# Patch stage with one joined chain of GpSimd's small arithmetic per unit, and four pieces of the first feed-forward pass moved in their engines' programs

**Profiler page.** One profiled execution on the slowest core, in us unless ns is written; L12 is line 12 of the kernel. 1 busy time (PEld: TensorE's weight loads), 2 busy tenths in 40 slices (PEclk: granted clock), 3 DMA queues, 4 the chain that ended last, 5 costly groups with the idle time before them and its releaser, 6 DMA issues. The chain is left out here.

```text
span 3304.1 us, 94922 instructions
## 1 busy us (share of the span) xinstructions
PE 2859.4 (87%) x31229; PEld 2189.6 (66%) x31229; DVE 2298.8 (70%) x5357; ACT 1870.2 (57%) x3666; POOL 1478.1 (45%) x2213
## 2 busy tenths in 40 slices
PE   4777737999999999999999986888892999999998
PEld 4777724555555555555555545788882888888887
DVE  4666636777777777777777745656653777777776
ACT  3666615666666666666666655656661444444443
POOL 3666632333333344444444311466666344444444
PEclk8888858999999999999999998999996999999999
DMA  5444324555556566666666644434332343344343
GB/s 134 128 116 129 85 57 110 148 148 148 150 148 151 150 154 169 156 164 161 161 160 161 155 107 119 125 117 129 123 120 102 63 69 65 68 67 69 66 68 49
DMA packets 514473, 393.85 MB, mean 119 GB/s; under 512 B 222433, under 2 KB 487683, under 8 KB 514179
## 3 DMA queue, kind: packets, MB, share of 16 engines
q1 hardware_dynamic: 474146, 338.79, 39.4%
q0 software_dynamic: 38496, 46.38, 7.9%
q10 hardware_dynamic: 1536, 4.82, 0.6%
HBM read 232.59 MB, written 155.42 MB: 117 GB/s over the span
## 5 line engine op out<-in xcount | busy, mean ns | idle before, releaser
L657 DVE TENSOR_REDUCE a_mx<-a_mxp 98x4 f32<-98x784 f32 x768 | 746.4, 972 | 296.2 <-PE a_mxp L806 294.1
L533 ACT ACTIVATE a_pt<-a_st 98x784 f32<-98x784 f32 x768 | 631.6, 822 | 201.2 <-PE a_st L792 199.7
L1553 POOL DMA_INDIRECT out_dram<-f_yo,f_idg x202 | 330.2, 1635 | 420.4 <-DVE f_yo L1887 386.8
L479 POOL TENSOR_TENSOR a_cn<-a_ctxs,a_rec 128x392 f32<-128x392 f32 x192 | 189.7, 1016 | 523.8 <-DMA a_rec<-a_recip 523.8
L1627 ACT ACTIVATE f_hf<-f_bank,f_b1c 128x256 f32<-128x256 f32 x606 | 253.8, 472 | 236.7 <-PE f_bank L878 236.7
L868 PE MATMUL a_pr<-a_pf,a_cn 128*98 128x192 f32 x1536 | 331.9, 346 | 7.8 <-POOL a_cn L479 4.6
L821 PE MATMUL a_pv<-a_pt,a_vp 98*32 98x196 f32 x6144 | 337.5, 337 | 0.8 <-ACT a_ctxs L564 0.5
L806 PE MATMUL a_mxp<-a_kst,a_qst 48*128 48x196 f16 x3072 | 261.4, 248 | 61.7 <-DMA a_kst<-a_qk 42.2
L2043 PE MATMUL f_bank<-f_w2h,f_hh 128*128 x1212 | 298.9, 247 | 15.2 <-DVE f_hl L1871 14.0
L2044 PE MATMUL f_bank<-f_w2h,f_hl 128*128 x1212 | 298.2, 246 | 0.0
L2045 PE MATMUL f_bank<-f_w2l,f_hh 128*128 x1212 | 298.2, 246 | 0.0
(11 more groups left out here) (306 smaller groups left out, 7878.4 us busy)
## 6 DMA issues: line engine op xcount, KB each, us to landing
a_rec<-a_recip SPq DMA_DIRECT2D x256, 147.0 KB, 3.5
t_rows<-in_x_dram SPq DMA_DIRECT2D x84, 392.0 KB, 5.7
a_qst<-a_qk SPq DMA_DIRECT2D x256, 110.2 KB, 3.2
a_kst<-a_qk SPq DMA_DIRECT2D x256, 110.2 KB, 3.0
f_xg<-f_listed SPq DMA_DIRECT2D x101, 264.0 KB
a_qk<-a_qkh SPq DMA_DIRECT2D x128, 196.0 KB, 2.6
a_qk<-a_qkl SPq DMA_DIRECT2D x128, 98.0 KB, 2.7
a_qk<-a_qkh SPq DMA_DIRECT2D x128, 98.0 KB, 2.4
```

Of the source, the lines that this page charges most:

```text
L533: act.activation(pt[k % PT][:].rearrange("p j a t -> p j (a t)"), st_ps[0:half_t, :, 0:unit_t], ACT.Exp, scale=sm_scale).then_inc(exp_s, 1)
L657: dve.tensor_reduce(mx[:, a, :, 2 * p:2 * p + 2].rearrange("p q j -> p j q"), mx_ps[0:half_t, :, 0:unit_t].rearrange("p j (q t) -> p j q t ...
L1553: pool.indirect_dma_start(out, bass.IndirectOffsetOnAxis(ap=idg[i % 3][:, t:t + 1], axis=0), yo[i % 3][:, t, :], None, compute_op=ALU.add) ...
```

**Old kernel.**

| what | us |
|---|---|
| time, median of 3 executions | 3275.29 |
| lowest and highest of them | 3263.19, 3321.31 |
| the profiled execution's own time | 3305.81 |
| its span | 3304.1 |
| TensorE busy, share of the span | 2859.4, 87% |
| VectorE busy | 2298.8, 70% |
| ScalarE busy | 1870.2, 57% |
| GpSimd busy | 1478.1, 45% |

**Task.**

```python
# patch stage
x = x.reshape(B, c, h, P1, w, P2)
x = jnp.transpose(x, (0, 2, 4, 3, 5, 1)).reshape(B, h * w, P1 * P2 * c)
x = _layernorm(x, ln1_g, ln1_b)
x = jnp.einsum('bnd,de->bne', x, W) + b
x = _layernorm(x, ln2_g, ln2_b)
...
# first feed-forward pass: the dense layer, and the gates of the experts
x = x + jax.nn.gelu(x @ mlp_w1 + mlp_b1, approximate=False) @ mlp_w2 + mlp_b2
xm = _ln(x, ln2_g, ln2_b)
logits = xm @ gate_w.T + gate_b
topv, topi = jax.lax.top_k(logits, TOPK)
gates = jax.nn.softmax(topv, axis=-1)
```

**Change tried.** In the patch stage the scale and shift of A and of C lie in one tile of four columns and are worked out by one chain of four small operations per step; A runs three units ahead of C, not two; GpSimd does D before that chain, and SyncE issues the loads before the store. Six small column loads move from SyncE's queue to ScalarE's. In the first feed-forward pass the hidden layer's first part comes before the affine step (ScalarE), the low parts of the next tokens before the second part of the hidden layer (VectorE), and the transposes of the next tokens and the prefix sums (TensorE) move within the step.

```diff
@@ -933,37 +933,34 @@
         b2 = sb("b2", [R, dim], F32)
         rows = [sb(f"rows{i}", [R, chans, line], F32) for i in range(2)]
         stats = sb("stats", [R, 2, 2, 6], F32)
-        mv = [sb(f"mv{i}", [R, 2, 2], F32) for i in range(2)]
-        rstd = [sb(f"rstd{i}", [R, 2], F32) for i in range(2)]
-        shift = [sb(f"shift{i}", [R, 2], F32) for i in range(2)]
-        eps = sb("eps", [R, 2], F32)
-        minus_half = sb("minus_half", [R, 2], F32)
+        mv = [sb(f"mv{i}", [R, 4, 2], F32) for i in range(2)]
+        rstd = [sb(f"rstd{i}", [R, 4], F32) for i in range(3)]
+        shift = [sb(f"shift{i}", [R, 4], F32) for i in range(3)]
+        eps = sb("eps", [R, 4], F32)
+        minus_half = sb("minus_half", [R, 4], F32)
+        minus_one = sb("minus_one", [R, 4], F32)
         xn = [sb(f"xn{i}", [R, feats], F32) for i in range(2)]
         xh = [[sb(f"xh{i}{t}", [128, KT, R], F16) for t in range(2)] for i in range(2)]
         xl = [[sb(f"xl{i}{t}", [128, KT, R], F16) for t in range(2)] for i in range(2)]
         stats2 = sb("stats2", [R, 2, 6], F32)
-        mv2 = [sb(f"mv2_{i}", [R, 2, 2], F32) for i in range(2)]
         spacer = sb("spacer", [R, 1], F32)
-        minus_one = sb("minus_one", [R, 2], F32)
-        rstd2 = [sb(f"rstd2_{i}", [R, 2], F32) for i in range(2)]
-        shift2 = [sb(f"shift2_{i}", [R, 2], F32) for i in range(2)]
-        eps2 = sb("eps2", [R, 2], F32)
         yn = [sb(f"yn{i}", [R, 2, dim], F32) for i in range(YN)]
 
         turned = [ps(f"turned{i}", [128, 2, 512]) for i in range(2)]
         yp = [ps(f"yp{i}", [128, 512]) for i in range(2)]
 
-        consts, w_in, w_ok, bp_s = sem("consts"), sem("w_in"), sem("w_ok"), sem("bp_s")
+        consts, w_in, col_in, row_in, w_ok, bp_s = sem("consts"), sem("w_in"), sem("col_in"), sem("row_in"), sem("w_ok"), sem("bp_s")
         rows_in = [sem(f"rows_in{i}") for i in range(2)]
-        st_s, mv_s, rsqrt_s, sh_s = sem("st_s"), sem("mv_s"), sem("rsqrt_s"), sem("sh_s")
+        st_s, mv_s, norm_s = sem("st_s"), sem("mv_s"), sem("norm_s")
         xn_s, tr_s, xh_s, xl_s = sem("xn_s"), sem("tr_s"), sem("xh_s"), sem("xl_s")
-        yp_s, sh2_s, st2_s, mv2_s, rsqrt2_s, yn_s = (sem("yp_s"), sem("sh2_s"), sem("st2_s"), sem("mv2_s"), sem("rsqrt2_s"), sem("yn_s"))
+        yp_s, st2_s, mv2_s, yn_s = sem("yp_s"), sem("st2_s"), sem("mv2_s"), sem("yn_s")
         aff, out_s = sem("aff"), [sem(f"out_s{i}") for i in range(YN)]
 
-        LAG = {"A": 2, "B": 1, "C": 0, "D": -1}
+        LAG = {"A": 3, "B": 1, "C": 0, "D": -1}
+        FIRST, NORM = -3, 4
 
         def steps(body):
-            for s in range(-2, NU + 1):
+            for s in range(FIRST, NU + 1):
                 body(s, {k for k, lag in LAG.items() if 0 <= s + lag < NU})
 
         def patches(buf, col):
@@ -989,21 +986,10 @@
             for k in range(KT):
                 c, q = divmod(k, per)
                 sp.dma_start(wraw[:, k, :], w_view[c, q * 128:(q + 1) * 128, :]).then_inc(w_in, 16)
-            for col, vec in ((gcol, ln1_g), (bcol, ln1_b)):
-                for c in range(chans):
-                    v = vec.rearrange("(q p c) -> c p q", c=chans, p=128)[c]
-                    sp.dma_start(col[:, c * per:(c + 1) * per], v, allow_slow_non_contiguous=True).then_inc(w_in, 16)
             for t, vec in ((bias_row, bias), (g2, ln2_g), (b2, ln2_b)):
-                sp.dma_start(t[:], vec.partition_broadcast(R)).then_inc(w_in, 16)
+                sp.dma_start(t[:], vec.partition_broadcast(R)).then_inc(row_in, 16)
 
             def step(s, kinds):
-                if "D" in kinds:
-                    u = s - 1
-                    g, v = divmod(u, UPG)
-                    wait(sp, aff, 2 * (u + 1))
-                    to = out_rows[g // 2 * G_IMG:(g // 2 + 1) * G_IMG, g % 2 * G_ROWS:(g % 2 + 1) * G_ROWS, 2 * v:2 * v + 2]
-                    sp.dma_start(to.rearrange("i h x d -> i h (x d)"),
-                                 yn[u % YN][:].rearrange("r x d -> r (x d)")).then_inc(out_s[u % YN], 16)
                 if "B" in kinds:
                     u = s + 1
                     g, v = divmod(u, UPG)
@@ -1013,6 +999,13 @@
                             wait(sp, st_s, 4 * u)
                         for which in range(v * N_LOADS // 4, (v + 1) * N_LOADS // 4):
                             load(sp, g + 1, which)
+                if "D" in kinds:
+                    u = s - 1
+                    g, v = divmod(u, UPG)
+                    wait(sp, aff, 2 * (u + 1))
+                    to = out_rows[g // 2 * G_IMG:(g // 2 + 1) * G_IMG, g % 2 * G_ROWS:(g % 2 + 1) * G_ROWS, 2 * v:2 * v + 2]
+                    sp.dma_start(to.rearrange("i h x d -> i h (x d)"),
+                                 yn[u % YN][:].rearrange("r x d -> r (x d)")).then_inc(out_s[u % YN], 16)
 
             steps(step)
             for i in range(YN):
@@ -1022,10 +1015,10 @@
         def _(pool):
             pool.memset(ident[:], 0.0).then_inc(consts, 1)
             pool.memset(ones[:], 1.0).then_inc(consts, 1)
-            pool.memset(eps[:], EPS).then_inc(consts, 1)
+            pool.memset(eps[:, 0:2], EPS).then_inc(consts, 1)
             pool.memset(minus_half[:], -0.5).then_inc(consts, 1)
             pool.memset(minus_one[:], -1.0).then_inc(consts, 1)
-            pool.memset(eps2[:], EPS * WSCALE * WSCALE).then_inc(consts, 1)
+            pool.memset(eps[:, 2:4], EPS * WSCALE * WSCALE).then_inc(consts, 1)
             pool.memset(first_two[:], 0.0).then_inc(consts, 1)
             pool.memset(row_mask[:], 0.0).then_inc(consts, 1)
             pool.wait_ge(consts, 8)
@@ -1036,39 +1029,46 @@
             pool.affine_select(out=ident[:], in_=ident[:], compare_op=ALU.not_equal, fill=1.0, base=0,
                                pattern=[[-1, 128]], channel_multiplier=1).then_inc(consts, 1)
 
+            pool.wait_ge(row_in, 16 * 3)
+
             def step(s, kinds):
-                if "A" in kinds:
-                    u, b = s + 2, s % 2
-                    wait(pool, mv_s, 2 * (u + 1))
-                    wait(pool, xn_s, 2 * (u - 1))
-                    rsqrt(pool, rsqrt_s, u * RSQRT_OPS, mv[b][:, :, 1], rstd[b][:], eps[:], minus_half[:])
-                    wait(pool, rsqrt_s, RSQRT_OPS * (u + 1))
-                    pool.tensor_tensor(shift[b][:], mv[b][:, :, 0], rstd[b][:], ALU.mult).then_inc(sh_s, 1)
-                    wait(pool, sh_s, 2 * u + 1)
-                    pool.tensor_tensor(shift[b][:], shift[b][:], minus_one[:], ALU.mult).then_inc(sh_s, 1)
-                if "C" in kinds:
-                    u, b = s, s % 2
-                    wait(pool, mv2_s, 2 * (u + 1))
-                    wait(pool, yn_s, 2 * (u - 1))
-                    rsqrt(pool, rsqrt2_s, u * RSQRT_OPS, mv2[b][:, :, 1], rstd2[b][:], eps2[:], minus_half[:])
-                    wait(pool, rsqrt2_s, RSQRT_OPS * (u + 1))
-                    pool.tensor_tensor(shift2[b][:], mv2[b][:, :, 0], rstd2[b][:], ALU.mult).then_inc(sh2_s, 1)
-                    wait(pool, sh2_s, 2 * u + 1)
-                    pool.tensor_tensor(shift2[b][:], shift2[b][:], minus_one[:], ALU.mult).then_inc(sh2_s, 1)
                 if "D" in kinds:
                     u, b = s - 1, (s - 1) % YN
                     wait(pool, yn_s, 2 * (u + 1))
                     pool.tensor_tensor(yn[b][:], yn[b][:], g2[:].unsqueeze(1).to_broadcast([R, 2, dim]), ALU.mult).then_inc(aff, 1)
                     wait(pool, aff, 2 * u + 1)
                     pool.tensor_tensor(yn[b][:], yn[b][:], b2[:].unsqueeze(1).to_broadcast([R, 2, dim]), ALU.add).then_inc(aff, 1)
+                if "A" in kinds or "C" in kinds:
+                    at = NORM * (s - FIRST)
+                    cs = slice(0 if "A" in kinds else 2, 4 if "C" in kinds else 2)
+                    m, r, h = mv[s % 2], rstd[s % 3], shift[s % 3]
+                    if "A" in kinds:
+                        wait(pool, mv_s, 2 * (s + 4))
+                        wait(pool, xn_s, 2 * (s + 1))
+                    if "C" in kinds:
+                        wait(pool, mv2_s, 2 * (s + 1))
+                        wait(pool, yn_s, 2 * (s - 2))
+                    pool.tensor_tensor(r[:, cs], m[:, cs, 1], eps[:, cs], ALU.add).then_inc(norm_s, 1)
+                    pool.wait_ge(norm_s, at + 1)
+                    pool.tensor_tensor(r[:, cs], r[:, cs], minus_half[:, cs], ALU.pow).then_inc(norm_s, 1)
+                    pool.wait_ge(norm_s, at + 2)
+                    pool.tensor_tensor(h[:, cs], m[:, cs, 0], r[:, cs], ALU.mult).then_inc(norm_s, 1)
+                    pool.wait_ge(norm_s, at + 3)
+                    pool.tensor_tensor(h[:, cs], h[:, cs], minus_one[:, cs], ALU.mult).then_inc(norm_s, 1)
 
             steps(step)
 
         @block.scalar
         def _(act):
+            per = KT // chans
+            for col, vec in ((gcol, ln1_g), (bcol, ln1_b)):
+                for c in range(chans):
+                    v = vec.rearrange("(q p c) -> c p q", c=chans, p=128)[c]
```

(36 more changed lines are left out.)

**After the run.** Change in run time: -3.3%.

| what | before | after |
|---|---|---|
| time, median us | 3298.3 (4 executions, 3263.19 to 3344.27) | 3164.37 (4 executions, 3150.03 to 3170.06) |
| ratio of times, 95% interval | | 0.967 (0.961 to 0.974) |
| span of the profiled execution | 3304.1 | 3165.3 |
| TensorE busy | 2859.4, 87% | 2813.0, 89% |
| GpSimd busy | 1478.1, 45% | 1451.9, 46% |

A forecast was written before the change was run, and what follows sets the result against it. The prediction took a loop through GpSimd to bound the patch stage, with no engine full. Its sum was 3275 - 86 + 10 - 12 = 3187 us, between 3150 and 3240 us.

The forecast's parts named there:

- What bounds the patch stage: Patch stage: a loop through GpSimd bounds it, ScalarE waiting for the first shift and TensorE for ScalarE, 6.8 us a unit.
- The half of the small operations: Patch stage, GpSimd: halving the small operations, with A three units ahead, should remove TensorE's wait of 71.6 us.
- 5.2 us a unit instead of 6.8: Patch stage: each unit shortens from 6.8 to 5.2 us, which over 54 units gives 86 us.
- The clock: Patch stage, TensorE: the low clock behind each stall, 0.88 in the profile, goes with the stall; no separate time given.
- 10 us back for the loads and the longer start: Patch stage: 4.7 MB a group must land in five shorter steps and one start step is added, costing 10 us.
- 12 us for the feed-forward pass: First feed-forward pass: earlier low parts can take TensorE's wait, 24 us over 416 us; half counted, 12 us gained.
- The waits for the prefix sums: First feed-forward pass, TensorE: prefix waits of 3.3 us were called small and given no term.
- The one for the patch stage: Patch stage: 86 us gained from shorter units, against 10 us given back for loads and the added step.
- The other way out: Patch stage: second normalisation waits for the joined chain, unit stays at 6.8 us or above, 3290 us; within 2% had 0.23.

**Why the prediction was right in the sum, and which step of it failed.**

Forecast were 3187 us, between 3150 and 3240, and a kernel faster by over 2%; measured were 3164.37 us and a ratio of 0.967 (0.961 to 0.974). The measured gain has two causes. In the patch stage the first statistics are taken one unit earlier, which takes away the step's stall, and SyncE issues its loads ahead of its store, without which the loads stop the stage instead; in the first feed-forward pass four pieces moved in their engines' programs take away waits of TensorE, most of all the one for the low parts. With the patch stage alone changed the kernel took 3226.8 us, with the feed-forward pass alone 3196.9, and with both 3164.4; the kernel before took 3298.3 beside the changed one and 3279.1 beside the two others. The four moved pieces are worth 69 to 75 us of the pass. The patch stage is worth 90 us against the traced execution of before (498.2 to 408.3), but 48 us against a shorter 456.3 us that the same code took in another trace.

**What bounds the patch stage.** I said that a loop through GpSimd does: ScalarE waits for the first shift, which stands behind the second chain and the large operations of an earlier unit. That is what the runs show. With the first statistics taken three units ahead, and nothing else changed, TensorE's wait for ScalarE in the stage went to 1.0 us and the plain step to 4.97 us, with GpSimd's work the same. With the joined chain but the old lead of two units the step was 10.25 us and the time 3439.0.

**The half of the small operations.** I named first that the change halves GpSimd's small operations, and no run shows that this gives time. TensorE's stall went with the lead alone, with two chains on GpSimd. It may still have a part in the last 12 us of the stage, together with the large operations moved ahead of the chain.

**5.2 us a unit instead of 6.8.** The step measured 5.0 us on the mean. The estimate from VectorE's own 4.6 us of work a unit was near: it now works 89.7 us in 100.

**The clock.** I said that the low clock behind each stall goes with it. In the trace of before TensorE waited 2.86 us, then ran at half clock, 1.2 GHz: its 192-column matmuls started 0.16 us apart until 198.5 us, and from 198.7 us on 0.08 us apart, at full clock, 2.4 GHz:

```profile
193.91 1.95 PE L1180 MATMUL t_turned<-t_ident,t_xn 112*128 112x112 f32 x12 [2.86 <-ACT t_xn L1087]
195.66 0.37 PE L878 MATMUL t_yp<-t_wh,t_xh 128*112 128x192 f16 x1
195.82 0.37 PE L878 MATMUL t_yp<-t_wl,t_xh 128*112 128x192 f16 x1
...
198.77 0.24 PE L878 MATMUL t_yp<-t_wl,t_xh 128*112 128x192 f16 x1
198.85 0.24 PE L878 MATMUL t_yp<-t_wh,t_xl 128*112 128x192 f16 x1
```

The granted clock was 0.88 from 160 to 260 us and is 1.00 there after the change. The Trainium skill, "TensorE: Matmul & The Clock Gate", section "Part 1: The HAM clock gate", has the spacing as columns over the clock, with about 2.5 ns more at full clock, an estimate of 160 and 82.5 ns here; the trace agrees with both.

**10 us back for the loads and the longer start.** I gave 10 us back because the rows of a group must land in shorter steps and one step is added at the start. The size is about right for the wrong reason. In the changed kernel the loads cost nothing in the steady stage. The first statistics began at 43.0 us instead of 36.2, and this is the 7 us that came back. What I had not seen is that the loads could have eaten the gain: with the lead alone VectorE waited 54.3 us for them and the kernel took 3276.0 us, no better than the 3276.5 of the kernel before beside it. The two swapped pieces on SyncE, the loads ahead of the store, which the prediction doesn't mention, saved 37 us of stage time (456.2 to 419.2).

**12 us for the feed-forward pass: this step failed.** The pass went from 517.3 to 442.8 us in the two traces, and from 511.5 to 442.8 with the patch stage changed in both. I had taken one row, TensorE's wait of 11.8 us in 200 for the low parts, scaled it to 24 us and counted half. The mechanism was right: with that piece put back alone the pass took 33.1 us more and the wait came back, at 28.2 us. The size was wrong three times over. The wait was counted half, and it went whole. The waits for the prefix sums were called small, and the two TensorE pieces are worth 10.2 us. ScalarE's piece, which the prediction doesn't name, is worth 12.2 us; what TensorE's waits show of it goes by way of VectorE, whose low half of the hidden layer comes later (TensorE's wait for it is 14.6 us with the piece put back and 9.2 us without). The better reading stood in the trace of before: from 2084 to 2500 us TensorE was busy for 362.9 of 416 us, and all its waits together were 52 us, not the 24 of one row. Even that was short. The changed kernel issues 416 matmuls in 40 us at full clock where before issued 362, so 13% of the time went.

**Why the sum held all the same.** By luck. The term for the feed-forward pass was some 60 us short. The one for the patch stage was 14 us short of the traces (76 against 90), but the traces flatter the change: the patch stage of before has a second rhythm that is 42 us shorter (456.3 against 498.2 us, in the kernel that left the stage as it was). What made up for it: the sum started from 3275 us, while the traced execution that the terms were read from took 3305.8 us, some 30 more. And the stages whose code is the same took 26 us more in the changed kernel's trace, 23 of them in the attention layers, where the two traces are the lowest and the highest of ten (1542 and 1565 us, the others 1551 to 1558). The other way out, a joined chain that holds the next unit, at 3290 us, did not come, since the lead takes the first shift out of that loop; without the lead it did, at 3439.0 us.

**What to carry to other kernels.**

In a pipeline over in-order engines, count how many steps ahead a value is made before counting operations: one step of lead took the stall away with no operation saved, and half the small operations, joined into one chain without it, made the step longer, 10.25 us. When work is taken a step earlier, look at once at the loads that feed it and at what stands ahead of them in the issuing engine's program. To size what a better order can give, take all the idle time of the engine that is nearly full: here 53 of 416 us, where the row of one wait gave 24 and the new order gave 69 to 75 over the whole pass. A single row is only the part that the last releaser shows. And look at more than one execution of the kernel before: a sum whose start is one execution and whose terms are read from another can come out right by accident.

**What the runs showed that I had not expected.**

**Two rhythms of one code.** The patch stage of the kernel before ran in steps of 4.97 and 8.69 us in turn (clock 0.88) in one trace, and of 5.82 and 6.20 us (clock 1.00) in another kernel's trace with the same stage, 498.2 against 456.3 us up to the attention stage. The times of the kernel before, 20 executions in all, lie in two groups, 12 from 3263 to 3279 us and 8 from 3306 to 3344 us, with none between; the changed kernel's four lie within 20 us. The one that was traced, in the slower rhythm, took 3305.8 us and is of the upper group. That the groups are the two rhythms is likely and not shown, as the others have no trace of their own. In the first trace a stall of 2.9 us is followed by the half clock, in the other a stall of at most 1.4 us is not, so the long stall seems to keep itself up; what decides between them at the start stays open. The granted clock of whole executions bears the two rhythms out: it is on record for 16 of the 20, at 0.942 to 0.948 in the six of the upper group and 0.954 to 0.960 in the ten of the lower. A clock lower by 0.12 over the some 390 us from the first statistics to the last normalisation makes 0.014 over the whole, by estimate, which is the size of this difference. With the feed-forward pass alone changed, three executions took 3187 to 3200 us at 0.962 to 0.964, and one 3246 us at 0.949. The time of a change measured against such a kernel depends on how many executions of each kind stand in the median.

**An earlier start that ended later.** In the changed kernel SyncE, which spent its first 19 us on the weights and the small loads, is done with them at 5 us and issues the second group's rows at once, while ScalarE's queue still issues the first group's. Timeline of the changed kernel, SyncE's queue, ScalarE's queue and VectorE:

```profile
5.04 7.72 SPq L978 DMA_DIRECT2D t_rows<-in_x_dram  x9
```

```profile
3.93 9.78 ACTq L978 DMA_DIRECT2D t_rows<-in_x_dram  x12
```

```profile
23.97 0.42 DVE L1122 SCALAR_TENSOR_TENSOR t_brow_parts<-t_brow_hi,t_row_mask,t_brow 112x192 f16<-112x192 f16 x1
42.99 1.48 DVE L1135 BATCH_NORM_STATS2 t_stats<-t_rows 112x6 f32<-112x384 f32 x3 [18.60 <-DMA t_rows<-in_x_dram]
```

VectorE was ready at 24.4 us, 11.8 us earlier than before, and waited 18.6 us for rows that came 6.8 us later than it had needed them before. The first group's twelve loads took 11.4 us from issue to landing on the median before and 19.2 us after, while all loads together moved as much in both, 246 to 257 GB/s from 10 to 30 us. That the second group's loads took the first group's bandwidth is the reading of these numbers; no run here took them apart.
